# A residual added by VectorE becomes a product with the identity, copied out by ScalarE

## The chip, the core and the metric

The kernel runs on one core of a Trainium2 chip. The metric is the device time of one execution in microseconds; the time before is the median of three runs. The engines are TensorE (PE, with its weight loads as PEld), VectorE (DVE), ScalarE (ACT), GpSimd (POOL) and SyncE (SP), each with its own list of instructions, which wait for each other by semaphores. Matrix products land in PSUM, which has eight banks of 512 f32 words in each of 128 partitions; everything else lies in SBUF.

## What is computed

The reference is a stack of six blocks on `x` of 4096 tokens with 128 channels each, in f32. Each block's result is added to `x`, which is normalised ahead of it:

```python
x = x + _L0_attn_ref(_layernorm(x), ...)   # time mixing, then channel mixing
x = x + _L0_xattn_ref(_layernorm(x), ...)  # causal attention to a context of 77
x = x + _L0_ffn_ref(_layernorm(x), ...)    # experts, two of eight for each token
x = x + _L1_attn_ref(_layernorm(x), ...)   # state space, then a feed-forward layer
x = x + _L1_xattn_ref(_layernorm(x), ...)  # attention
x = x + _L1_ffn_ref(_layernorm(x), ...)    # feed-forward with quantised values
```

Two of these blocks matter here. With `x` in them the normalised input, and `wkv` and `scan` recurrences over the tokens:

```python
# time mixing
h = layer_norm(x, ln1_w, ln1_b)
rwkv = sigmoid(xr @ Wr.T) * wkv(time_decay, time_first, xk @ Wk.T, xv @ Wv.T)
x = x + rwkv @ Wo.T
h = layer_norm(x, ln2_w, ln2_b)
# state space
nx = _layernorm(x, ln1_g, ln1_b)
x2 = x + scan(dt, bt, ct, mixed, gate) @ out_W + out_b
h = _layernorm(x2, ln2_g, ln2_b)
```

## The kernel before

The tokens are cut into 32 batches of 128 tokens. `mem.x` holds the residual stream and `mem.xl` the normalised input of the inner blocks, both with tokens in the partitions, 128 words of channels for each batch. A chunk is four batches, so 512 words of a partition and one PSUM bank; there are eight chunks, two (p = 0 and 1) to a turn, four turns.

Each engine's list of a stage is written by `skewed`: it takes functions with a lag, and in slot n it issues, in the order in which they are given, each function for chunk n + lag. A negative lag thus means that the function comes that many slots behind the chunk's main work, and after the last slot the functions with negative lags drain. The first and last turns are written out; turns between may run in a hardware loop. The counters of the semaphores are kept by `Steps`, which turns a name and a turn into a count to wait for.

Time mixing, in one slot. TensorE: `keys`, `values`, the transposes of the normalised batches, and `out` with lag -2, which multiplies the weighed values `rw` with `WoT` into bank 4 + p (L714). ScalarE: `inverses`, `keeps` (L644 to L653), `keys` (L632), `values`, a copy of the transposes, and `scalar_inner`, which writes the normalised input to `mem.xl` (L268) and counts the semaphore `kept`. VectorE: `past` (two instructions), `residual` with lag -3, the scaling for the norm, `state` (seven instructions) and `weighed` (L538) with lag -1, which makes `rw`. `residual` waits for the output product and for `kept`, adds the bank to `mem.xl` in place (L544), waits for that addition and takes the norm's statistics of the four batches (L329). After all eight chunks the statistics feed the next norm, which starts with small instructions at L198.

The scan of the state space, after its gates. VectorE: `steps_of_time` (lag 1: L1824, L1826), `scan` (L1831, L1833, and L1836, which makes `y` into `yT`) and `residual` (lag -2: L1842 and the statistics). ScalarE: `decays` (L1917), `softplus` (L1908 to L1912) and `scalar_inner` (L268). TensorE: `out`, which waits until the bank is free and for `y`, writes the bias of the output into bank p as a product from one partition (L1959), and adds the four products of `y` with `out_W` (L1961).

Engines issue in order. A wait at the head of an engine's list holds up all behind it.

Of the kernel before, what the change touches and what calls it, by code (L numbers as in the profile page):

```python
# [10 lines left out]
ALU = mybir.AluOpType  # L11
# [402 lines left out]
def time_mix_block(nc, mem, ctx, x_loaded, loaded, rest_loaded, sorted_h):  # L414
# [49 lines left out]
    dx = Steps(sem("residual_dve"), "add0 stats0 add1 stats1", 1)  # L464
# [15 lines left out]
    with nc.Block() as block:  # L480
# [19 lines left out]
        def _(dve):  # L500
# [102 lines left out]
        def _(act):  # L603
            for s in (n1.act, n1.kept, n2.act, ak, av, az, ai, ca):
                act.sem_inc(s.sem, s.credit())
# [55 lines left out]
            skewed(act, NIT, 2, (-1, inverses), (1, keeps), (2, keys), (1, values), (3, lambda it, p: n1.scalar_chunk(act, it, p)),  # L661
# [25 lines left out]
        def _(pe):  # L687
# [159 lines left out]
def attention_block(nc, mem, ctx, layer, v_mask_in, tokens, split):  # L847
# [13 lines left out]

    causal = layer == 0
# [34 lines left out]
    masks = sem("masks")  # L897
    setup = sem("setup") if causal else None
    cleared, padded = sem("cleared"), sem("padded")
    bias_pe, bias_dve = sem("bias_pe"), sem("bias_dve")  # L900
    weights_made = None if causal else sem("ffn_weights")
    rows_loaded = [sem("v_rows0"), sem("v_rows1")]
# [4 lines left out]
    k_split = sem("k_split")  # L907
# [26 lines left out]
    with nc.Block() as block:  # L934
        @block.sync
        def _(sp):
# [5 lines left out]
            sp.wait_ge(cleared, 1)  # L942
# [5 lines left out]
            sp.wait_ge(masks, 16)  # L948
            for p in range(2):
                sp.wait_ge(rows_loaded[p], NIT * ROWS_IN)  # L950

        @block.gpsimd
        def _(pool):
# [5 lines left out]
            pool.wait_ge(masks, 16)  # L959
            pool.memset(prob[:, :, 4 * GS:SPAN], 0.0).then_inc(padded, 1)  # L960
            pool.wait_ge(bias_dve, 2)
# [6 lines left out]
            pool.wait_ge(k_split, 2)  # L968

            def masked(it, n):  # L970
# [7 lines left out]
                pool.wait_ge(rows_loaded[p], it * ROWS_IN + ROWS_IN)  # L978
# [19 lines left out]
        def _(dve):  # L998
# [7 lines left out]
            if causal:  # L1006
                dve.wait_ge(bias_pe, 1)
# [3 lines left out]
            dve.wait_ge(bias_pe, 2)  # L1011
# [4 lines left out]
            dve.wait_ge(k_split, 1)  # L1016
# [27 lines left out]
        def _(act):  # L1044
# [26 lines left out]
            act.wait_ge(k_split, 2)  # L1071
# [38 lines left out]
        def _(pe):  # L1110
# [17 lines left out]
            pe.wait_ge(bias_dve, 1)  # L1128
            pe.matmul(bank(6)[:, C:2 * C], mem.ones[0:1, :], bias_row[0:1, :], start=True, stop=True).then_inc(bias_pe, 1)
            pe.wait_ge(bias_dve, 2)  # L1130
# [9 lines left out]
            pe.wait_ge(padded, 1)  # L1140
            pe.wait_ge(masks, 16)
# [585 lines left out]
def state_space_block(nc, mem, ctx):  # L1727
# [37 lines left out]
    so = Steps(sem("scan_add"), "add0 stats0 add1 stats1", 1)  # L1765
# [14 lines left out]
    with nc.Block() as block:  # L1780
# [7 lines left out]
        def _(dve):  # L1788
# [85 lines left out]
        def _(act):  # L1874
            for s in (n4.act, n4.kept, n5.act, ia, ca, sa, sk, fa):
# [43 lines left out]
            skewed(act, NIT, 2, (1, decays), (2, softplus), (0, lambda it, p: n4.scalar_inner(act, it, p)))  # L1919
# [13 lines left out]
        def _(pe):  # L1933
# [450 lines left out]
```

## Time and profile before

| what | value |
|---|---|
| median of 3 runs | 1233.73 us (1232.64 to 1234.37) |
| profiled execution | 1233.32 us, its span 1231.5 us |
| mean granted TensorE clock | 0.834 |
| VectorE busy | 852.5 us, 69% of the span |
| TensorE busy | 871.4 us, 71% |
| ScalarE busy | 730.6 us, 59% |

The span runs from the first to the last instruction of the profiled execution; its own time is 1.82 us longer. Busy shares are means over stages that have different limits.
### The profile page before, as it was taken

The numbers are of one execution on the slowest core, as the hardware profiler recorded it, in microseconds if no ns is written. First come the engines' busy times: TensorE is split into PE (matmuls) and PEld (weight loads), VectorE is DVE, ScalarE is ACT, GpSimd is POOL, SyncE is SP. The second block draws the span as 40 slices with busy tenths as digits, with TensorE's granted clock in tenths as the row PEclk, the third lists the DMA queues.
The fourth block names the chain that finished last, engine by engine and source line by source line (L and its number), as shares of the span: only waits on it lengthen the run. The fifth ranks groups of instructions, "written<-read, shape, count | busy, mean of one in ns | idle before, by whom it ended". The sixth has DMA issues, their size and how long they took to land. (4 is left out here: it accounts for less than half of the span.)

```text
span 1231.5 us, 24331 instructions
## 1 busy us (share of the span) xinstructions
PE 871.4 (71%) x7376; PEld 608.6 (49%) x7376; DVE 852.5 (69%) x1668; ACT 730.6 (59%) x1257; POOL 408.8 (33%) x456
## 2 busy tenths in 40 slices
PE   2873997589999772099999066678579998394007
PEld 1442676366666662078887033346256776142007
DVE  4999775256666570089998478877877776666994
ACT  3974643567777422088887058734468887277774
POOL 0000002346655167528888200000566665000000
PEclk9985898889999757599999579559879999597558
DMA  8900001101110013245552400000101010000002
GB/s 316 385 30 0 1 0 38 52 23 38 28 37 6 18 62 94 78 132 162 165 162 91 158 1 1 0 0 1 48 22 44 22 42 3 0 0 1 0 0 68
DMA packets 60303, 71.64 MB, mean 58 GB/s; under 512 B 6081, under 2 KB 39297, under 8 KB 60098
## 3 DMA queue, kind: packets, MB, share of 16 engines
q1 hardware_dynamic: 55088, 59.96, 15.9%
q0 software_dynamic: 4992, 10.36, 2.4%
q8 instruction: 39, 0.64, 0.2%
q10 hardware_dynamic: 146, 0.36, 0.1%
q14 instruction: 38, 0.31, 0.1%
HBM read 30.55 MB, written 30.02 MB: 49 GB/s over the span
## 5 line engine op out<-in xcount | busy, mean ns | idle before, releaser
L1024 DVE TENSOR_REDUCE attention<-psum 128x16 f32<-128x1232 f32 x64 | 92.3, 1442 | 101.0 <-PE psum L1155 100.9
L1398 POOL DMA_INDIRECT sorted_y<-experts x92 | 117.2, 1274 | 56.9 <-DVE experts L1528 29.1
L1104 ACT ACTIVATE attention<-psum 128x512 f32<-128x512 f32 x192 | 111.0, 595 | 36.6 <-PE psum L1162 36.1
L1162 PE MATMUL psum<-pack,attention 128*128 128x128 f32 x768 | 113.8, 285 | 6.6 <-ACT attention L1104 1.6
L958 POOL MEMSET attention<- 128x3072 f32 x2 | 5.3, 2660 | 338.6 <-POOLq L480 186.9
L1178 PE MATMUL psum<-attention 128*32 128x128 f32 x3072 | 112.3, 279 | 6.5
L1085 ACT ACTIVATE attention<-attention 128x1232 f32<-128x1232 f32 x64 | 78.9, 1232 | 45.1 <-DVE attention L1027 45.0
L1162 PEld LDWEIGHTS psum<-pack,attention 128*128 128x128 f32 x768 | 83.9, 143 | 30.5 <-issue 16.4
L1027 DVE TENSOR_TENSOR attention<-psum,attention 128x1232 f32<-128x1232 f32 x64 | 92.2, 1441 | 2.9
L1178 PEld LDWEIGHTS psum<-attention 128*32 128x32 f32 x3072 | 74.3, 109 | 38.4 <-ACT attention L1104 24.4
L980 POOL TENSOR_TENSOR attention<-attention 128x384 f32<-128x384 f32 x64 | 64.9, 1014 | 38.2 <-PE psum L1178 38.2
L1688 PE MATMUL psum<-experts_split 128*128 128x512 f32 x184 | 75.2, 409 | 1.0 <-DVE experts_split L1551 0.4
L1392 POOL DMA_INDIRECT sorted_h<-experts x64 | 61.6, 962 | 39.2 <-DVE experts L1465 20.0
L1690 PE MATMUL psum<-experts_split 128*128 128x512 f32 x184 | 72.7, 395 | 0.0
L1689 PE MATMUL psum<-experts_split 128*128 128x512 f32 x184 | 72.5, 394 | 0.0
L2089 PE MATMUL psum<-pack,ffn 128*1 128x128 f32 x5 | 1.8, 352 | 87.5 <-DVE ffn L2074 87.5
L993 POOL TENSOR_TENSOR x_res<-x_res,x_norm 128x128 f32<-128x128 f32 (+1 forms) x64 | 29.3, 458 | 91.7 <-ACT x_norm L1097 91.7
L1633 ACT ACTIVATE experts<-psum,experts 128x512 f32<-128x512 f32 x92 | 56.3, 700 | 2.3 <-PE psum L1690 2.3
L1155 PE MATMUL psum<-scores_split 32*128 32x308 f32 x768 | 46.3, 344 | 12.0 <-POOL scores_split L976 6.5
L239 ACT ACTIVATE rs<-rs 128x32 f32<-128x32 f32 x10 | 2.3, 229 | 81.6 <-DVE rs L208 71.9
L1696 PE MATMUL psum<-pack,experts 128*128 128x128 f32 x92 | 14.8, 286 | 49.0 <-DMA experts<-sorted_h 49.0
L2265 PE MATMUL psum<-ffn 128*128 128x512 f32 x96 | 45.5, 625 | 0.8 <-ACT ffn L2192 0.8
(321 smaller groups left out, 2299.3 us busy)
## 6 DMA issues: line engine op xcount, KB each, us to landing
sorted_h<-time_mix SPq DMA_DIRECT2D x65, 264.0 KB, 3.9
experts<-sorted_h SPq DMA_DIRECT2D x23, 264.0 KB, 3.2
experts<-in_w_moe SPq DMA_DIRECT2D x23, 260.0 KB, 2.7
experts<-in_w_moe SPq DMA_DIRECT2D x23, 256.0 KB, 3.0
attention<-attention SPq DMA_DIRECT2D x16, 154.0 KB
attention<-kv SPq DMA_DIRECT2D x16, 154.0 KB
pack<-in_pack SPq DMA_DIRECT2D x1, 2364.5 KB, 13.3
x_norm<-sorted_y SPq DMA_DIRECT2D x4, 512.0 KB, 5.4
```

What stands on the lines that cost most here:

```text
L980: pool.tensor_tensor(vm[:, n % 2], v_rows[:, p, b], v_mask, ALU.mult).then_inc(g.sem, 1)
L1024: dve.tensor_reduce(by_group(mx[:, n % 2].unsqueeze(2))[:, :, :, 0], scores, AX.X, ALU.max).then_inc(d.sem, 1)
L1027: dve.tensor_tensor(by_group(shifted[:, n % 2]), scores, by_group(mx[:, n % 2].unsqueeze(2).broadcast_to([128, H, S])), ALU.subtract).then ...
L1085: act.activation(prob[:, n % 2, 0:4 * GS], shifted[:, n % 2].rearrange("p h s -> p (h s)"), ACT.Exp, scale=ATT_SCALE).then_inc(a.sem, 1)
L1104: act.activation(pT[:, k], bank(4 + (NK * n + k) % 2), ACT.Copy).then_inc(af.sem, 1)
L1162: last = pe.transpose(bank(4 + (NK * n + k) % 2)[:, grp * T:(grp + 1) * T], prob[:, n % 2, grp * GS + 128 * k:grp * GS + 128 * k + 128], m ...
L1178: last = pe.matmul(bank(6 + n % 2)[rows, at:at + T], lhs[:, k, rows], pT[:, k, grp * T:(grp + 1) * T], start=(k == 0), stop=(k == NK - 1))
L1392: pool.indirect_dma_start(sorted_h, bass.IndirectOffsetOnAxis(slots[:, k, b:b + 1], 0), h_rows[:, b, :], None).then_inc(scattered, 16)
L1398: pool.indirect_dma_start(sorted_y, bass.IndirectOffsetOnAxis(dest[:, n, j:j + 1], 0), y_rows[:, p, j, :], None).then_inc(stored[p], 16)
L1688: pe.matmul(out, w_hi, x_lo, start=start, stop=False)
L1689: pe.matmul(out, w_lo, x_hi, start=False, stop=False)
L1690: return pe.matmul(out, w_hi, x_hi, start=False, stop=stop)
```

## The change

In time mixing and in the state space the residual is no longer added by VectorE. TensorE puts `mem.xl` into the output's bank as a product with the identity matrix, ahead of the output products, which accumulate on it, and ScalarE copies the sum from the bank to `mem.xl`. VectorE takes the statistics alone. In time mixing VectorE's `residual` gets the lag -4 in place of -3, and ScalarE's copy has -3. In the state space ScalarE's copy has the lag -1, its `scalar_inner` moves from lag 0 to 1, and TensorE's `out` issues the bias and the identity product ahead of its wait for `y`. Two semaphores are added for the copies; to make room for them, semaphores of the two attention layers are shared, with the counts of the second layer raised by what the first has left.

```diff
@@ time mixing: semaphores
-    dx = Steps(sem("residual_dve"), "add0 stats0 add1 stats1", 1)
+    ar = Steps(sem("residual_act"), "add0 add1", 1)
+    dx = Steps(sem("residual_dve"), "stats0 stats1", 1)
@@ time mixing: VectorE
             def residual(it, p, final=False):
-                xl = chunk(mem.xl, it, p)
-                dve.wait_ge(po.sem, po.done(it, f"out{p}"))
-                dve.wait_ge(n1.kept.sem, n1.kept.done(it, f"kept{p}"))
-                dve.tensor_tensor(xl, xl, batches(bank(4 + p)), ALU.add).then_inc(dx.sem, 1)
-                dve.wait_ge(dx.sem, dx.done(it, f"add{p}"))
+                dve.wait_ge(ar.sem, ar.done(it, f"add{p}"))
                 for j in range(CH):
                     last = take_stats(dve, mem, it, p * CH + j, mem.xl)
                 last.then_inc(dx.sem, 1)
 
-            skewed(dve, NIT, 2, (1, past), (-3, residual), (3, lambda it, p: n1.vector_chunk(dve, it, p)), (0, state), (-1, weighed))
+            skewed(dve, NIT, 2, (1, past), (-4, residual), (3, lambda it, p: n1.vector_chunk(dve, it, p)), (0, state), (-1, weighed))
@@ time mixing: ScalarE
-            skewed(act, NIT, 2, (-1, inverses), (1, keeps), (2, keys), (1, values), (3, lambda it, p: n1.scalar_chunk(act, it, p)),
+            def residual(it, p, final=False):
+                act.wait_ge(po.sem, po.done(it, f"out{p}"))
+                act.activation(chunk(mem.xl, it, p), batches(bank(4 + p)), ACT.Copy).then_inc(ar.sem, 1)
+
+            skewed(act, NIT, 2, (-1, inverses), (-3, residual), (1, keeps), (2, keys), (1, values), (3, lambda it, p: n1.scalar_chunk(act, it, p)),
                    (0, lambda it, p: n1.scalar_inner(act, it, p)))
@@ time mixing: TensorE
             def out(it, p, final=False):
                 pe.wait_ge(dr.sem, dr.done(it, f"rw{p}"))
-                pe.wait_ge(dx.sem, dx.done(it - 1, f"add{p}"))
+                pe.wait_ge(ar.sem, ar.done(it - 1, f"add{p}"))
+                pe.wait_ge(n1.kept.sem, n1.kept.done(it, f"kept{p}"))
+                pe.matmul(batches(bank(4 + p)), mem.mat("ident"), chunk(mem.xl, it, p), start=True, stop=False)
                 for j in range(CH):
-                    last = pe.matmul(bank(4 + p)[:, j * C:(j + 1) * C], rw[:, p, j * T:(j + 1) * T], mem.mat("WoT"), start=True, stop=True)
+                    last = pe.matmul(bank(4 + p)[:, j * C:(j + 1) * C], rw[:, p, j * T:(j + 1) * T], mem.mat("WoT"), start=False, stop=(j == CH - 1))
                 last.then_inc(po.sem, 1)
@@ state space: VectorE
             def residual(it, p, final=False):
-                xl = chunk(mem.xl, it, p)
-                dve.wait_ge(se.sem, se.done(it, f"out{p}"))
-                dve.wait_ge(n4.kept.sem, n4.kept.done(it, f"kept{p}"))
-                dve.tensor_tensor(xl, xl, bt(bank(p)), ALU.add).then_inc(so.sem, 1)
-                dve.wait_ge(so.sem, so.done(it, f"add{p}"))
+                dve.wait_ge(ar.sem, ar.done(it, f"add{p}"))
@@ state space: ScalarE
-            skewed(act, NIT, 2, (1, decays), (2, softplus), (0, lambda it, p: n4.scalar_inner(act, it, p)))
+            def residual(it, p, final=False):
+                act.wait_ge(se.sem, se.done(it, f"out{p}"))
+                act.activation(chunk(mem.xl, it, p), bt(bank(p)), ACT.Copy).then_inc(ar.sem, 1)
+
+            skewed(act, NIT, 2, (1, decays), (-1, residual), (2, softplus), (1, lambda it, p: n4.scalar_inner(act, it, p)))
@@ state space: TensorE
             def out(it, p, final=False):
-                pe.wait_ge(so.sem, so.done(it - 1, f"add{p}"))
+                pe.wait_ge(ar.sem, ar.done(it - 1, f"add{p}"))
+                pe.matmul(bank(p), mem.ones[0:1, :], biases, start=True, stop=False)
+                pe.wait_ge(n4.kept.sem, n4.kept.done(it, f"kept{p}"))
+                pe.matmul(bt(bank(p)), mem.mat("ident"), chunk(mem.xl, it, p), start=False, stop=False)
                 pe.wait_ge(sd.sem, sd.done(it, f"y{p}"))
-                pe.matmul(bank(p), mem.ones[0:1, :], biases, start=True, stop=False)
@@ attention, the pattern of its semaphores
+    def shared(name):
+        if layer == 0:
+            mem.attention_sems[name] = sem(name)
+        return mem.attention_sems[name]
-    masks = sem("masks")
+    masks = shared("masks")
-            pool.wait_ge(masks, 16)
+            pool.wait_ge(masks, 16 * layer + 16)
```

## Rows read from the trace of the kernel before

**Rows 1.** The page: its first line and the granted clock in 40 slices.

```profile
span 1231.5 us, 24331 instructions
...
PEclk9985898889999757599999579559879999597558
```

**Rows 2.** Busy time by stretch: length, each engine, granted clock, DMA share, GB/s.

```profile
36.56:110.80 74.24, 50.84 (x162) 27.57 (x161) 73.44 (x128) 56.77 (x107) 0.00 (x0) 0.86 0.39 142
106.41:113.14 6.73, 4.15 (x16) 3.56 (x16) 5.87 (x18) 0.77 (x2) 0.00 (x0) 0.50 0.00 0
775.67:814.35 38.68, 28.74 (x72) 15.95 (x71) 32.73 (x64) 20.93 (x44) 0.00 (x0) 0.50 0.00 0
770.00:780.00 10.00, 8.08 (x20) 4.56 (x20) 9.24 (x13) 9.84 (x21) 0.00 (x0) 0.50 0.00 0
826.00:830.00 4.00, 4.00 (x21) 3.03 (x21) 3.22 (x8) 1.29 (x3) 0.00 (x0) 0.88 0.00 0
```

**Rows 3.** VectorE's timeline in time mixing: start, length, line, tiles, [idle before].

```profile
61.76 0.68 DVE L544 TENSOR_TENSOR x_norm<-x_norm,psum 128x512 f32<-128x512 f32 x1
62.48 0.87 DVE L329 BATCH_NORM_STATS2 bn<-x_norm 128x6 f32<-128x128 f32 x4
63.27 1.10 DVE L247 TENSOR_SCALAR time_mix<-x_res,mean,rs 128x128 f32<-128x128 f32 x4
```

**Rows 4.** VectorE's timeline at the end of time mixing.

```profile
106.41 0.69 DVE L538 TENSOR_TENSOR time_mix<-time_mix 128x512 f32<-128x512 f32 x1
...
111.36 0.69 DVE L544 TENSOR_TENSOR x_norm<-x_norm,psum 128x512 f32<-128x512 f32 x1 [0.50 <-PE psum L714]
112.08 0.87 DVE L329 BATCH_NORM_STATS2 bn<-x_norm 128x6 f32<-128x128 f32 x4
```

**Rows 5.** TensorE's timeline in time mixing: products of 512 columns, output products.

```profile
81.29 1.81 PE L696 MATMUL psum<-hT,time_mix 128*128 128x512 f32 x2
82.94 1.02 PE L697 MATMUL psum<-hT,time_mix 128*128 128x512 f32 x2
83.80 1.02 PE L696 MATMUL psum<-hT,time_mix 128*128 128x512 f32 x2
...
90.53 1.05 PE L714 MATMUL psum<-pack,time_mix 128*128 128x128 f32 x8
...
107.15 4.17 PE L714 MATMUL psum<-pack,time_mix 128*128 128x128 f32 x16 [5.41 <-DVE time_mix L538]
```

**Rows 6.** ScalarE's timeline in one slot of time mixing.

```profile
79.61 0.63 ACT L657 ACTIVATE time_mix<-time_mix 128x512 f32<-128x512 f32 x1 [0.42 <-DVE time_mix L530]
...
82.75 0.63 ACT L644 ACTIVATE time_mix<-time_mix 128x512 f32<-128x512 f32 x1 [1.84 <-DVE time_mix L513]
...
85.89 0.58 ACT L632 ACTIVATE time_mix<-psum 128x512 f32<-128x512 f32 x1
```

**Rows 7.** TensorE's timeline in the scan: bias and output products, first and last.

```profile
771.90 2.07 PE L1959 MATMUL psum<-rows,ones 1*128 1x512 f32 x2 [11.47 <-DVE state_space L1836]
773.90 2.08 PE L1961 MATMUL psum<-pack,state_space 128*128 128x128 f32 x8
775.90 2.07 PE L1959 MATMUL psum<-rows,ones 1*128 1x512 f32 x2
...
812.24 2.08 PE L1961 MATMUL psum<-pack,state_space 128*128 128x128 f32 x8
```

**Rows 8.** VectorE's timeline in the scan: an addition, the last y, the end.

```profile
780.08 0.68 DVE L1842 TENSOR_TENSOR x_norm<-x_norm,psum 128x512 f32 x1
780.90 1.00 DVE L329 BATCH_NORM_STATS2 bn<-x_norm  x4
...
808.83 0.69 DVE L1836 TENSOR_TENSOR state_space<-state_space 128x512 f32<-128x512 f32 x1
...
815.07 0.87 DVE L329 BATCH_NORM_STATS2 bn<-x_norm 128x6 f32<-128x128 f32 x4
```

**Rows 9.** ScalarE's timeline in the scan, its longest wait in a slot.

```profile
789.78 0.72 ACT L1917 ACTIVATE state_space<-state_space 128x508 f32<-128x508 f32 x1 [2.98 <-DVE state_space L1824]
```

More of the change, by code:

```diff
@@ L603, in _ @@
         def _(act):
-            for s in (n1.act, n1.kept, n2.act, ak, av, az, ai, ca):
+            for s in (n1.act, n1.kept, n2.act, ak, av, az, ai, ar, ca):
                 act.sem_inc(s.sem, s.credit())
@@ L941, in _ @@
                 sp.wait_ge(context.act.sem, context.act.done(NIT - 1, "v1"))
-            sp.wait_ge(cleared, 1)
+            sp.wait_ge(cleared, layer + 1)
             with sp.Fori(0, NIT) as it:
@@ L947, in _ @@
                         sp.dma_start(v_rows[r0:r1, p, :, k, :], chunk(vals, it, p)[s:s + r1 - r0]).then_inc(rows_loaded[p], 16)
-            sp.wait_ge(masks, 16)
+            sp.wait_ge(masks, 16 * layer + 16)
             for p in range(2):
-                sp.wait_ge(rows_loaded[p], NIT * ROWS_IN)
+                sp.wait_ge(rows_loaded[p], (layer + 1) * NIT * ROWS_IN)
         @block.gpsimd
@@ L958, in _ @@
             pool.memset(v_rows[:, :, :, :, :], 0.0).then_inc(cleared, 1)
-            pool.wait_ge(masks, 16)
+            pool.wait_ge(masks, 16 * layer + 16)
             pool.memset(prob[:, :, 4 * GS:SPAN], 0.0).then_inc(padded, 1)
-            pool.wait_ge(bias_dve, 2)
+            pool.wait_ge(bias_dve, 2 * layer + 2)
             with pool.Fori(0, NIT) as it:
@@ L967, in _ @@
                 pool.wait_ge(context.act.sem, context.act.done(NIT - 1, "v1"))
-            pool.wait_ge(k_split, 2)
+            pool.wait_ge(k_split, 2 * layer + 2)
             def masked(it, n):
@@ L977, in masked @@
                                    mask, ALU.mult).then_inc(g.sem, 1)
-                pool.wait_ge(rows_loaded[p], it * ROWS_IN + ROWS_IN)
+                pool.wait_ge(rows_loaded[p], (it + layer * NIT) * ROWS_IN + ROWS_IN)
                 pool.wait_ge(ef.sem, n_of(ef, it, "O", n - 2))
@@ L1006, in _ @@
             if causal:
-                dve.wait_ge(bias_pe, 1)
+                dve.wait_ge(bias_pe, 2 * layer + 1)
                 dve.tensor_tensor(bias_row[0:1, :], mem.row("bo0"), bank(6)[0:1, 0:C], ALU.add).then_inc(bias_dve, 1)
@@ L1010, in _ @@
                 dve.tensor_copy(bias_row[0:1, :], mem.row("bo1")).then_inc(bias_dve, 1)
-            dve.wait_ge(bias_pe, 2)
+            dve.wait_ge(bias_pe, 2 * layer + 2)
             dve.tensor_copy(bias[:, :], bank(6)[:, C:2 * C]).then_inc(bias_dve, 1)
             norm.vector_pass(dve)
-            dve.wait_ge(k_split, 1)
+            dve.wait_ge(k_split, 2 * layer + 1)
             dve.tensor_tensor(k_lo, kT, k_hi, ALU.subtract).then_inc(k_split, 1)
@@ L1070, in _ @@
                 act.activation(k_hi.bitcast(F32R), kT, ACT.Copy).then_inc(k_split, 1)
-            act.wait_ge(k_split, 2)
+            act.wait_ge(k_split, 2 * layer + 2)
             def query_highs(it, p):
@@ L1127, in _ @@
                 pe.sem_inc(bias_pe, 1)
-            pe.wait_ge(bias_dve, 1)
+            pe.wait_ge(bias_dve, 2 * layer + 1)
             pe.matmul(bank(6)[:, C:2 * C], mem.ones[0:1, :], bias_row[0:1, :], start=True, stop=True).then_inc(bias_pe, 1)
-            pe.wait_ge(bias_dve, 2)
+            pe.wait_ge(bias_dve, 2 * layer + 2)
             with pe.Fori(0, NIT) as it:
@@ L1139, in _ @@
                 pe.wait_ge(setup, 2)
-            pe.wait_ge(padded, 1)
-            pe.wait_ge(masks, 16)
+            pe.wait_ge(padded, layer + 1)
+            pe.wait_ge(masks, 16 * layer + 16)
             def score(it, n):
@@ L1764, in state_space_block @@
     sd = Steps(sem("scan_dve"), "state0 gated0 y0 state1 gated1 y1", 1)
-    so = Steps(sem("scan_add"), "add0 stats0 add1 stats1", 1)
+    ar = Steps(sem("scan_add"), "add0 add1", 1)
+    so = Steps(sem("scan_stats"), "stats0 stats1", 1)
     bias_pe, bias_act = sem("bias_pe"), sem("bias_act")
@@ L1874, in _ @@
         def _(act):
-            for s in (n4.act, n4.kept, n5.act, ia, ca, sa, sk, fa):
+            for s in (n4.act, n4.kept, n5.act, ia, ca, sa, sk, ar, fa):
                 act.sem_inc(s.sem, s.credit())
@@ L1966, in _ @@
             skewed(pe, NIT, 2, (0, out))
[L1967 removed]
+            pe.wait_ge(ar.sem, ar.done(NIT - 1, "add1"))
             def hidden(it, p):
```

9 lines of the change are left out of this document (4 added, 5 removed).

## The prediction

> **What bounds the kernel now.** I read the page first: the profiled execution spans 1231.5 us and took 1233.32 us, so 1.82 us lie around the span and stay as they are [rows 1]. The median of the three runs is 1233.73, so the profiled run is 0.41 us below it, and a sum made against it holds for the median within 0.03%. The line of the granted clock on that page says that TensorE runs at one level in some stages and at half of it in others; what it was in each stage matters below.
>
> The change touches two stages, so I asked for the busy time of each engine in those two stretches [rows 2]. In the loop of time mixing, 36.56 to 110.80 us, VectorE is busy 73.44 of 74.24 us. It has no gaps there: an instruction taken from VectorE ahead of the last few is worth its whole pitch. In the last 6.7 us of the stage (106.41 to 113.14) VectorE is busy 5.87 us and TensorE runs at 0.50. In the scan of the state space, 775.67 to 814.35 us, VectorE is busy 32.73 of 38.68 us and TensorE 28.74, all of it at 0.50, which is the 1.2 GHz level. So VectorE leads there as well, but TensorE is close behind it, at half clock.
>
> Then I read VectorE's timeline around L544 and L1842, the additions that go, and at the end of each stage [rows 3, 4, 8]; TensorE's timeline for what its products cost at either clock [rows 5, 7]; and ScalarE's idle time, since it takes the copy [rows 6, 9].
>
> **Time mixing, ahead of the drain.** L544 starts at 61.76, the statistics that follow it at 62.48, the next stage's instruction at 63.27 [rows 3]. The addition costs 0.72 of pitch, the four statistics 0.79, together 1.51. VectorE's list gives the residual a lag of -4 in place of -3. Before the product of chunk 6 is released (L538 at 106.41), five residuals of 1.51 stood (chunks 0 to 4); after it four times the statistics alone (chunks 0 to 3). That is 7.55 against 3.16 us: 4.4 us earlier.
>
> ScalarE pays for that with one Copy of 128x512 out of PSUM a chunk; the same shape is L632, 0.58 us [rows 6]. In a full slot ScalarE waits 0.42 us ahead of L657 and 1.84 ahead of L644, both times for VectorE. The slot loses 0.72 us and gains about 0.55 of work, so some 1.0 us of waiting is left, and the copy is hidden. If that cover were gone, each us over it would be paid in each of the six slots that have a residual. The copy asks for the output product of three chunks back, which TensorE ended in the slot before; nothing queues behind it that VectorE wants soon.
>
> TensorE pays one more f32 product of 128x512, two instructions, with the identity. Such a product has a pitch of 0.86 at full clock (82.94 to 83.80) and 1.65 at half (81.29 to 82.94) [rows 5]. The bias row of the scan, as wide but from one partition, has 2.0 at half clock [rows 7]. At half clock I take 1.8, in the middle, with 1.65 and 2.0 as bounds. Inside the loop it is hidden: TensorE is busy 50.84 of 74.24 us [rows 2], and the eight products add 7 to 14.
>
> **Time mixing, the drain.** Here it is not hidden. The identity product is written behind the wait for rw, so it can't run ahead. Before, L538 of chunk 6 started at 106.41, the last output product ended at 107.15 + 4.17 = 111.32, the addition began at 111.36, the statistics at 112.08, and the stage ended at 112.95 [rows 4, 5]. From L538 to the end of TensorE's work it was 4.91 us. After TensorE's end the old tail was 1.63 us; the new one is a copy and the statistics, 0.04 + 0.58 + 0.05 + 0.87 = 1.54, equal within 0.1. What counts is TensorE: from L538 0.74 us to its start, then twice (identity + output). The four output products of a chunk cost 1.05 at full clock and 2.07 at half (4.17 for two chunks) [rows 5]. At half clock that is 0.74 + 2 x (1.8 + 2.05) = 8.4, so 3.5 us worse; at full clock 0.74 + 2 x (0.86 + 1.05) = 4.6, 0.3 better. The clock may rise inside this work, as it does in the trace during products of 128 rows in 826 to 830 us (0.88) [rows 2]. I take the middle, 1.6 us worse. Time mixing in all: -4.4 + 1.6 = -2.8 us, between -0.9 and -4.7.
>
> **The scan of the state space.** VectorE loses five additions ahead of the last y (chunks 0 to 4; in the loop each has a pitch of 0.82, from 780.08 to 780.90) [rows 8]: 4.1 us. If VectorE went on setting the pace, y of chunk 7 would end at 808.83 + 0.69 - 4.1 = 805.4; an output at full clock 1.05, the copy 0.65 with its waits, the statistics 0.9: the stage would end at 808.0 in place of 815.07 + 0.87 = 815.94, a gain of 7.9. The old tail had both the wait for TensorE and the additions of chunks 5, 6 and 7 in it.
>
> But TensorE gets one more product there too. At half clock a chunk is now bias 2.0 (771.90 to 773.90), identity 1.8, output 2.0 (773.90 to 775.90) [rows 7], 5.8 us, bounds 5.65 and 6.0. The change writes bias and identity ahead of the wait for y, so TensorE doesn't wait for much any more: the first output still ends near 775.9 - 2.0 + 0.05 = 773.95 (its bias and identity go ahead of y), and seven more chunks of 5.8 end at 814.55. With 1.55 for copy and statistics the stage ends at 816.1, which is 0.2 later than before. So at half clock TensorE becomes the bound and eats all of the gain; at full clock a chunk of it is half of that, 2.9 us, and VectorE decides. ScalarE's inner scaling moves one slot ahead, and its copy stands before softplus of three chunks on; ScalarE waits up to 2.98 us a slot for VectorE ahead of L1917 [rows 9], more than the 0.6 that it takes on, so I cost both at nothing; without that cover they cost 0.6 a chunk.
>
> Which clock it will be the trace doesn't settle. In 770 to 780 us TensorE was busy 8.08 of 10 us and the granted clock was 0.50, with half of its time in the bias row from one partition; in 826 to 830, with products of 128 rows alone, it was 0.88 [rows 2]. The new stream has two thirds of its time in 128-row products, so it lies between the two. The Trainium skill, page "TensorE: Matmul & The Clock Gate", part 1 on the clock gate, says that the throttled state is the default and that activity releases it; by that alone the scan's stream would have run at full clock already. The trace disagrees: 0.50 with 8.08 of 10 us busy. I take the middle of +0.2 and -7.9: -3.9 us.
>
> The rest of the diff (semaphores that two attention layers share, counts raised by the layer) adds no instruction and changes no order: nothing, in both directions.
>
> **Sum.** -2.8 - 3.9 = -6.7 against 1233.32: 1226.6 us, 0.6% less than before.
>
> **Rivals.** First, *TensorE at half clock takes both stages*: -0.9 and +0.2 make -0.7, 1232.6 us, no change. For it speaks that both stretches run at 0.50 today [rows 2]; against it, that the added products are of the kind under which the clock came back. The same time comes out if ScalarE lacks the room in time mixing; against that stands its waiting of 2.26 us a slot.
>
> Second, *TensorE at full clock in both*: -4.7 and -7.9, 1220.7 us. The rows of 826 to 830 speak for it, those of 770 to 780 against it. It is the result that the Trainium skill's rule on the clock gate, the same page and part, would give here.
>
> Third, on the other side, *a wait per chunk in TensorE's new queue*. Its identity product waits for ScalarE's kept, which now stands behind the copy of the output of two chunks before and behind softplus. TensorE in order then holds up the output, the copy, softplus and so VectorE. The stage is as long as before at a chunk of 5.78 us on TensorE; the whole is slower by 0.2%, 2.5 us, when time mixing gives only 0.9 and the chunk is over 6.26, that is with over 0.46 of waiting in each. With 0.7 of it (6.5), the stage ends at 773.95 + 45.5 + 1.55 = 821.0, 5.1 later, and the whole takes 1237.5. Against it: ScalarE's idle time [rows 9].
>
> **How the numbers follow.** The middle case has a chance of 0.55 (1223.5 to 1230.5), half clock 0.22 (1230.5 to 1235), full clock 0.13 (1219 to 1223.5), the wait 0.10 (1235 to 1240). A measurement of this kernel tells 0.2%, about 2.5 us, from no change. Faster by more than that: all of the middle, all of full clock, and a little of half clock, which starts below 1231.3: 0.70. Within it 0.20, slower 0.10. The range leaves out the wait and half of full clock: 1221.5 to 1234.
>
> **What would show it.** L544 and L1842 are gone from VectorE, with eight copies on ScalarE at 0.58 to 0.6 each; L538 of chunk 6 starts near 102.0; in time mixing VectorE still has no gaps up to there, then waits for TensorE in the drain; in the scan the granted clock is above 0.50 for part of the time, and VectorE's slots shrink by about 0.8 us. I am wrong if VectorE or ScalarE waits in the loop of time mixing, if the scan's TensorE has gaps behind kept, or if the clock stays at one level in both stages.

## The result and the profile after

The changed kernel takes 1220.5 us, the median of five runs (1219.3 to 1225.32); the kernel before, on the same chip, 1232.64. The ratio is 0.9903 with a 95% interval of 0.9881 to 0.9924, so it is faster by about 1%. The forecast was 1226.6 us with a range from 1221.5 to 1234: the direction held, and the time lies 1.0 us below the range. The profiled execution took 1220.69 us, and its span is 12.6 us shorter than before [rows 1]. The page's first line and the granted clock in 40 slices:

```profile
span 1218.9 us, 24365 instructions
...
PEclk9995898889999857599999569689789999597558
```

**Where the time went.** Line L198 is the first instruction of the small sums behind the statistics, once in each stage that ends in a norm; I use its starts as milestones, and call such a start the norm of the stage. VectorE's timeline after, around the four that matter (start, length, line, tiles, [idle before]):

```profile
26.79 1.23 DVE L511 TENSOR_TENSOR_SCAN time_mix<-time_mix 128x516 f32<-128x516 f32 x1 [5.34 <-ACT time_mix L629]
110.11 0.21 DVE L198 TENSOR_TENSOR bn_sums<-bn 128x32 f32<-128x32 f32 x1 [0.19 <-DVE bn L329]
709.21 0.21 DVE L198 TENSOR_TENSOR bn_sums<-bn 128x32 f32<-128x32 f32 x1 [0.96 <-PEq L1346]
805.62 0.21 DVE L198 TENSOR_TENSOR bn_sums<-bn 128x32 f32<-128x32 f32 x1 [0.16 <-DVE bn L329]
```

The first row is the first scan of time mixing, L511; the other three are L198. The same four stood at 27.80, 113.14, 711.75 and 816.10 in the kernel before. The differences between neighbours, with the start and the end of the span, give the stages:

| stretch | before | after | difference | forecast |
|---|---|---|---|---|
| start to the first scan of time mixing | 27.80 | 26.79 | -1.01 | 0 |
| time mixing, from its first scan to its norm | 85.34 | 83.32 | -2.02 | -2.8 (-0.9 to -4.7) |
| from there to the norm ahead of the state space | 598.61 | 599.10 | +0.49 | 0 |
| state space, norm to norm | 104.35 | 96.41 | -7.94 | -3.9 (+0.2 to -7.9) |
| from there to the end of the span | 415.4 | 413.3 | -2.1 | 0 |

The state space gave twice what was forecast. 2.6 us (-1.01, +0.49, -2.1) come from stretches in which the change adds and removes no instruction; there it alters the counts of the attention layers' semaphores alone.

**Time mixing.** Busy time of each engine after, by stretch (length, PE, PEld, DVE, ACT, POOL, granted clock, DMA share, GB/s), first the loop, then the drain; it answers to [rows 2]:

```profile
36.56:101.02 64.46, 50.23 (x156) 25.74 (x154) 63.98 (x106) 57.02 (x109) 0.00 (x0) 0.92 0.44 159
...
101.02:110.11 9.09, 6.62 (x20) 4.36 (x20) 4.59 (x20) 2.46 (x5) 0.00 (x0) 0.64 0.01 2
```

In the loop VectorE is busy 63.98 of 64.46 us, still without gaps, with ScalarE now at 57.02: the copy is hidden. In the drain, the last chunks behind the loop, VectorE is idle half of the time. Its timeline there, which answers to [rows 4] (L539 was L538):

```profile
101.02 0.69 DVE L539 TENSOR_TENSOR time_mix<-time_mix 128x512 f32<-128x512 f32 x1
...
106.22 0.87 DVE L329 BATCH_NORM_STATS2 bn<-x_norm 128x6 f32<-128x128 f32 x4 [2.35 <-ACT x_norm L660]
109.05 0.87 DVE L329 BATCH_NORM_STATS2 bn<-x_norm 128x6 f32<-128x128 f32 x4 [1.96 <-ACT x_norm L660]
```

TensorE's timeline there, which answers to [rows 5] (L715 is the identity product, L717 the output products):

```profile
101.77 2.08 PE L715 MATMUL psum<-x_norm,pack 128*128 128x512 f32 x2 [2.98 <-DVE time_mix L539]
103.64 1.92 PE L717 MATMUL psum<-pack,time_mix 128*128 128x128 f32 x8
105.34 1.91 PE L715 MATMUL psum<-x_norm,pack 128*128 128x512 f32 x2
107.05 1.33 PE L717 MATMUL psum<-pack,time_mix 128*128 128x128 f32 x8
```

And ScalarE's, whose copies answer to the copy in [rows 6]:

```profile
105.59 0.60 ACT L660 ACTIVATE x_norm<-psum 128x512 f32<-128x512 f32 x1 [3.27 <-PE psum L717]
108.42 0.60 ACT L660 ACTIVATE x_norm<-psum 128x512 f32<-128x512 f32 x1 [2.24 <-PE psum L717]
```

L539 of chunk 6 starts 5.39 us earlier than before, of which 1.01 was there already at the first scan: 4.4 come from the loop, as forecast. (From the first scan to this instruction it takes 74.20 to 74.24 us in the changed kernel and in every run below that has the change in time mixing, and 78.59 to 78.61 in the three kernels that have not.) From there to L198 it was 6.73 us and is 9.09: 2.4 are given back, since the chain identity, output, copy, statistics now runs twice in a row, three of its four products (an identity product, or the four output products of a chunk) at about 1.9 to 2.1 us. How dear the drain is hangs on the granted clock: with the same code it takes 9.09 to 9.18 us at 0.63 to 0.64 (here, e4, e6, e10) and 7.75 to 7.89 at 0.78 (e1, e3, e5).

**The scan.** VectorE's timeline after, which answers to [rows 8] (L1833 was L1824, L1845 makes `y`):

```profile
772.60 0.69 DVE L1845 TENSOR_TENSOR state_space<-state_space 128x512 f32<-128x512 f32 x1
774.16 0.69 DVE L1833 SCALAR_TENSOR_TENSOR state_space<-state_space 128x512 f32<-128x512 f32 x1 [0.88 <-ACT state_space L1917]
...
788.86 0.69 DVE L1845 TENSOR_TENSOR state_space<-state_space 128x512 f32<-128x512 f32 x1 [0.26 <-DVE state_space L1842]
789.47 0.87 DVE L329 BATCH_NORM_STATS2 bn<-x_norm  x4
...
793.97 0.69 DVE L1845 TENSOR_TENSOR state_space<-state_space 128x512 f32<-128x512 f32 x1 [0.23 <-DVE state_space L1842]
...
802.02 0.69 DVE L1845 TENSOR_TENSOR state_space<-state_space 128x512 f32<-128x512 f32 x1
...
804.59 0.87 DVE L329 BATCH_NORM_STATS2 bn<-x_norm 128x6 f32<-128x128 f32 x4 [0.33 <-ACT x_norm L1926]
```

The last `y` starts at 802.02 in place of 808.83, 6.81 earlier; 2.54 of that was there at the norm ahead of the stage, so VectorE gained 4.27 up to there. From the last `y` to L198 it was 7.27 us and is 3.60: 3.67 more. TensorE's timeline, which answers to [rows 7] (L1967 bias, L1969 identity, L1972 output):

```profile
775.23 1.73 PE L1972 MATMUL psum<-pack,state_space 128*128 128x128 f32 x8
...
778.90 1.05 PE L1972 MATMUL psum<-pack,state_space 128*128 128x128 f32 x8
779.89 1.12 PE L1967 MATMUL psum<-rows,ones 1*128 1x512 f32 x2
781.25 1.12 PE L1969 MATMUL psum<-x_norm,pack 128*128 x2 [0.25 <-ACT x_norm L268]
784.21 2.08 PE L1972 MATMUL psum<-pack,state_space 128*128 128x128 f32 x8 [1.84 <-DVE state_space L1845]
...
790.09 1.91 PE L1972 MATMUL psum<-pack,state_space 128*128 128x128 f32 x8
...
795.80 1.69 PE L1972 MATMUL psum<-pack,state_space 128*128 128x128 f32 x8
...
802.77 1.16 PE L1972 MATMUL psum<-pack,state_space 128*128 128x128 f32 x8
```

And the busy time and granted clock in four stretches of the scan:

```profile
766.90:776.60 9.70, 9.31 (x21) 4.98 (x22) 8.50 (x11) 8.97 (x18) 0.00 (x0) 0.50 0.00 0
776.60:783.50 6.90, 5.53 (x19) 2.39 (x18) 5.65 (x12) 6.26 (x13) 0.00 (x0) 0.99 0.00 0
783.50:797.00 13.50, 12.79 (x30) 7.21 (x31) 12.23 (x26) 11.87 (x24) 0.00 (x0) 0.50 0.00 0
797.00:807.00 10.00, 6.83 (x28) 3.41 (x26) 9.06 (x30) 3.63 (x9) 0.00 (x0) 0.99 0.00 1
```

These rows explain the size. The clock goes to and fro: 0.50, full, 0.50, full, where it was 0.50 throughout before. In the first half-clock stretch the second output starts 2.63 us behind its `y` (775.23 and 772.60); by the fourth, with a full stretch between them, it is down to 0.74 (784.21 and 783.47). In the second half-clock stretch the outputs start 5.88 and 5.71 us apart (784.21, 790.09, 795.80), as the forecast had it (5.8), and TensorE falls behind VectorE, whose `y` come 5.39 and 5.11 apart (783.47, 788.86, 793.97). But it has fallen behind by only about one microsecond when the clock comes back: the output follows its `y` by 0.74, 1.23 and 1.83 us. In the full stretch a chunk takes TensorE about 3.1 us, it catches up and waits for VectorE again (802.77 follows `y` of 802.02 by 0.75). So little of the lag reaches VectorE ahead of the drain (a wait of 0.29 us for softplus, at 779.73, behind a copy that had waited 1.05 for its output), and the drain itself falls in a full stretch.

ScalarE shows the new wait of the stage. Its timeline ahead of VectorE's wait of 0.88 us at 774.16, with the copy in front of softplus (which ends with L1917). The copy itself did not wait here; ScalarE is busy 8.97 us of the 9.70 from 766.90 on:

```profile
771.47 0.60 ACT L1926 ACTIVATE x_norm<-psum 128x512 f32<-128x512 f32 x1
...
773.27 0.63 ACT L1917 ACTIVATE state_space<-state_space 128x512 f32<-128x512 f32 x1
```

Where ScalarE had waited up to 2.98 us for VectorE in a slot [rows 9], it now waits 2.76 for the last output and at most 1.05 for one ahead of it.

### The profile page after: what moved, and what is told of

The parts are those of the page before. It is cut to its first block and busy times, and to the rows that moved or that the text cites. A ratio compares the mean times of both kernels' runs of the same rounds, so it can differ in the third digit from the quotient of the medians.

```text
span 1218.9 us, 24365 instructions
## 1 busy us (share of the span) xinstructions
PE 878.7 (72%) x7408; PEld 610.5 (50%) x7408; DVE 840.5 (69%) x1652; ACT 737.6 (61%) x1273; POOL 408.5 (34%) x456
## 5 line engine op out<-in xcount | busy, mean ns | idle before, releaser
L1170 PEld LDWEIGHTS psum<-pack,attention 128*128 128x128 f32 x768 | 84.0, 143 | 31.0 <-issue 16.5
L1163 PE MATMUL psum<-scores_split 32*128 32x308 f32 x768 | 46.4, 344 | 11.8 <-POOL scores_split L984 6.5
L984 POOL TENSOR_TENSOR scores_split<-x_norm,pack 128x308 fp32r<-128x308 f32 x64 | 45.6, 712 | 0.0
```

The costliest lines, as they stand in the source:

```text
L1170: last = pe.transpose(bank(4 + (NK * n + k) % 2)[:, grp * T:(grp + 1) * T], prob[:, n % 2, grp * GS + 128 * k:grp * GS + 128 * k + 128], m ...
```

## The experiments

Each run is read by its ratio to the kernel before, and by two stretches of its trace with the milestones above: time mixing (85.34 before, 83.32 after) and the state space (104.35 and 96.41). Medians of the kernel before beside them: 1234.11 (e1 to e4), 1234.1 (e5 to e8), 1233.54 (e9 to e11).

### Each part alone

e1 keeps the change in time mixing and puts the scan back as it was; e2 the reverse. The edits are those of the diff above, reversed for one stage.

> The changed kernel with the state space put back as it was before; time mixing keeps the change. Theory (each stage gains by itself; outside the two stages nothing is gained but what the clock happens to do): time mixing ends 2.0 us earlier counted from its first scan, the scan of the state space takes 51.6 us again, and the time lies 2 to 4 us under the kernel before. Rival (the 2.7 us that the changed trace shows outside the two stages belong to the change, by way of the shared semaphores): the time lies 4.5 us or more under the kernel before, though only 2.0 us of it come from the stage.

> The changed kernel with time mixing put back as it was before; the state space keeps the change. Theory: the scan takes 43.5 to 44.5 us as in the changed kernel, and the time lies 8 to 10 us under the kernel before. Rival (the scan gained because the shift by time mixing put it into a luckier stretch of the clock): the scan takes 46 us or more and the gain is 5 us or less.

e1: 1227.79 us, 0.995 (0.9934 to 0.9966); time mixing 81.95, the state space 103.77. e2: 1223.96 us, 0.9928 (0.9903 to 0.9953); 85.33 and 96.32. By the stretches each part acts in its own stage and nearly leaves the other alone: -3.4 and -0.6, and 0.0 and -8.0. The larger part is the scan's. The scan did not gain by being shifted into a luckier stretch of the clock, as e2's rival has it: its stage starts 2.2 us later in e2 and 3.2 us earlier in e8 than in the changed kernel, and takes 96.32 to 96.41 in all three. By the medians e1 gains 6.3 us, over the 2 to 4 that were expected and as much as its rival asked for (4.5 or more, out of the shared semaphores). Its trace shows no such gain: outside the two stages the profiled execution is 0.9 us longer than before. But that execution (1230.38) is the second slowest of its five runs, which spread over 4.1 us, so what the faster ones gained outside the stages is not shown. By the medians e2 gains 10.2, just over the 8 to 10 expected, and the two parts add up to 16.5 us, more than both together give (12.1 in the changed kernel, 13.5 in e7, which differs from it by one order of issue). So medians here tell the parts apart by some 4 us and no better; the stretches do it to a few tenths.

### What the identity product does to the clock

e3 leaves the identity product out of the scan: the residual is missing from the output there.

```diff
-                pe.matmul(bt(bank(p)), mem.mat("ident"), chunk(mem.xl, it, p), start=False, stop=False)
```

> In the scan the identity product is left out, so ScalarE copies out the output without the residual; the residual of that block is missing from the result. TensorE's chunk is bias and output again, 4.0 us at half clock. Theory A (the identity product is what brings the clock back, and so pays for itself): the granted clock stays at 0.50 through the scan, VectorE keeps its pace of about 5.2 us a slot all the same, and the stage ends within 1.5 us of the changed kernel, on either side. Theory B (TensorE's added work still costs time in the scan): the stage is over 2 us shorter than in the changed kernel.

1222.68 us, 0.9909 (0.9891 to 0.9926); the state space 97.57. The stage does less than the changed kernel and takes 1.2 us longer. Busy time and clock of its scan, in one stretch:

```profile
770.00:810.00 40.00, 29.58 (x75) 16.66 (x74) 33.81 (x82) 28.07 (x56) 0.00 (x0) 0.50 0.00 0
```

And its last statistics, on VectorE's timeline:

```profile
804.52 0.87 DVE L329 BATCH_NORM_STATS2 bn<-x_norm 128x6 f32<-128x128 f32 x4 [1.89 <-ACT x_norm L1926]
```

The clock stays at 0.50 all through, and the drain waits 1.89 us for the last copy, where the changed kernel waits 0.33. From the first `y` to the last e3 is the faster one, 33.01 us against 33.41; from the last `y` to the norm it takes 5.16 against 3.60. So the identity product costs VectorE 0.4 us in the loop, gives 1.6 back in the drain by the clock that comes with it, and pays for itself. The totals (0.9909 and 0.9903) are too close to show that; the stretches do.

e4 issues the identity product twice a chunk, and e5 the bias row twice.

```diff
+                pe.matmul(bt(bank(p)), mem.mat("ident"), chunk(mem.xl, it, p), start=True, stop=True)   # e4
+                pe.matmul(bank(p), mem.ones[0:1, :], biases, start=True, stop=True)                     # e5
```

> In the scan the identity product is issued twice, once ahead of the bias row, which overwrites it. At half clock a chunk of TensorE is 7.6 us, at full clock 3.8, against VectorE's slot of 5.2. Theory A (the clock comes back under a stream of products of 128 rows without gaps): the granted clock is well above 0.50 in the scan, more of it than in the changed kernel, and the time is 0 to 3 us over the changed kernel. Theory B (half clock holds, and TensorE was merely hidden): eight chunks of 7.6 set the stage, and the time is 13 to 17 us over the changed kernel.

> In the scan the bias row, a product from one partition, is issued twice, the first one overwritten by the second; the identity product stands once. At half clock a chunk of TensorE is 2.0 + 2.0 + 1.8 + 2.0 = 7.8 us, 0.2 more than with the identity twice. Theory A (it is products of 128 rows that bring the clock back, rows from one partition don't): the granted clock stays at 0.50 for most of the scan, TensorE sets its pace, and the stage is 5 to 17 us longer than in the changed kernel. Theory C (any work without gaps brings it back): the stage looks like that with the identity twice, 3 to 4 us longer than in the changed kernel, with the clock at 1.0 for most of it.

e4: 1223.89 us, 0.9912 (0.9896 to 0.9929); the state space 99.82, 3.4 over the changed kernel. e5: 1229.71 us, 0.9973 (0.996 to 0.9986); 103.58, 7.2 over. Both add a product of 512 columns to each chunk. The 3.4 lie just over the 0 to 3 us that were expected of e4, the 7.2 within the 5 to 17 of e5. Busy time and clock in e4, first its half-clock stretch, then the rest of the scan:

```profile
767.00:777.00 10.00, 9.62 (x17) 4.08 (x18) 6.55 (x9) 6.51 (x13) 0.00 (x0) 0.50 0.00 0
777.00:803.00 26.00, 23.31 (x76) 10.16 (x77) 22.65 (x44) 22.88 (x47) 0.00 (x0) 1.00 0.00 0
```

And in e5, the same:

```profile
765.00:784.00 19.00, 18.46 (x37) 9.29 (x38) 14.66 (x22) 13.64 (x28) 0.00 (x0) 0.50 0.00 0
784.00:791.00 7.00, 7.00 (x23) 3.32 (x22) 4.30 (x9) 6.19 (x13) 0.00 (x0) 0.95 0.00 0
791.00:801.00 10.00, 9.55 (x24) 5.29 (x22) 9.20 (x19) 7.48 (x15) 0.00 (x0) 0.53 0.00 0
```

Twice the identity: half clock up to 777, then full for all of the 26 us. What e4 loses it loses in the half-clock stretch, where VectorE waits 4.18 us for softplus behind a copy that waits 3.37 for TensorE. Twice the bias: half clock for 19 us in which TensorE is busy 18.46, and half again later. While the clock is at 0.50, e5's TensorE needs some 7.5 us a chunk and sets the pace, which is the first rival's mechanism at work: VectorE is busy only 14.66 of those 19 us and waits 2.18 and 2.28 us for softplus. The two runs differ also in the order of the products in a chunk; that the kind of product and not the order makes the difference is the likelier reading, since e3, without any identity product, stays at 0.50.

### What issuing ahead is worth

e6 moves the bias and the identity product of the scan behind the wait for `y`.

```diff
                 pe.wait_ge(ar.sem, ar.done(it - 1, f"add{p}"))
-                pe.matmul(bank(p), mem.ones[0:1, :], biases, start=True, stop=False)
                 pe.wait_ge(n4.kept.sem, n4.kept.done(it, f"kept{p}"))
-                pe.matmul(bt(bank(p)), mem.mat("ident"), chunk(mem.xl, it, p), start=False, stop=False)
                 pe.wait_ge(sd.sem, sd.done(it, f"y{p}"))
+                pe.matmul(bank(p), mem.ones[0:1, :], biases, start=True, stop=False)
+                pe.matmul(bt(bank(p)), mem.mat("ident"), chunk(mem.xl, it, p), start=False, stop=False)
```

> In the scan bias and identity product go back behind the wait for y; all else as in the changed kernel. Theory A (issuing them ahead of y is what hides TensorE's added work): after y a chunk needs 5.8 us at half clock or 2.9 at full, the output comes late for ScalarE's copy and so for softplus, and the last chunk pays all of it; the stage is 2 us longer at full clock and up to 7.5 at half. Rival (the order doesn't matter, since TensorE has room): within 1 us of the changed kernel.

1235.51 us, 1.0011 (1.0001 to 1.002): all of the gain is gone. The state space takes 110.42, 14.0 over the changed kernel and 6.1 over the kernel before. The waits in its scan (us in total, times, longest):

```profile
ACT x_norm L1926 <- PE psum L1972: 20.8, 6, 5.5
DVE state_space L1833 <- ACT state_space L1917: 11.2, 5, 4.6
DVE bn L329 <- ACT x_norm L1926: 6.7, 2, 4.6
```

Bias, identity and output now stand behind `y`, ScalarE's copy waits for them with softplus behind it, and VectorE's next step waits for softplus. The third rival has the same chain from the output on, but starts it at `kept`; here no product waits for `kept`, the waits are for `y`. The 14.0 us are far more than the 2 to 7.5 that were expected: a miss.

e9 takes the kernel before and issues its bias row ahead of the wait for `y`, with VectorE's addition kept.

```diff
                 pe.wait_ge(so.sem, so.done(it - 1, f"add{p}"))
-                pe.wait_ge(sd.sem, sd.done(it, f"y{p}"))
                 pe.matmul(bank(p), mem.ones[0:1, :], biases, start=True, stop=False)
+                pe.wait_ge(sd.sem, sd.done(it, f"y{p}"))
```

> The kernel before with one edit: in the scan the bias row goes ahead of the wait for y. VectorE keeps its additions in both stages. Theory (the gain of the scan comes from VectorE's five additions and the tail, and issuing ahead only keeps TensorE out of the way): the loop goes at VectorE's old pace, the tail loses one bias row of 2.0 us at half clock, so the scan is 1.5 to 2.5 us shorter than before. Rival (issuing ahead is the larger part of the gain by itself): 4 us or more.

1233.18 us, 0.9995 (0.9985 to 1.0004): no change, a miss. (Its stage is 1.6 us longer in the profiled execution, but ahead of the first `y`; from there to the norm it takes 44.86 us, and 44.95 in the kernel before.) The wait of the bias row in the scan, from the view of waits, first before, then in e9 (L1958 was L1959):

```profile
PE psum L1959 <- DVE x_norm L1842: 9.9, 5, 3.1
...
PE psum L1958 <- DVE x_norm L1842: 11.8, 5, 3.0
```

In five of the eight chunks it was the bank, and not `y`, that the bias row waited for before. In e9 TensorE reaches the bias earlier and then stands there for the bank, which VectorE's addition of two chunks before frees; that addition is behind `y` in VectorE's list. The `y` come at the same distances as before (774.69, 778.60, 783.00, 789.14, 796.26 against 771.15, 775.07, 779.47, 785.62, 792.74). So neither part of the change in the scan works alone: issuing ahead needs a bank that is free early, which ScalarE's copy provides (e9), and the copy without issuing ahead leaves the stage 6.1 us longer than before (e6). The Trainium skill, page "Perfetto Trace Analysis", section "Matmuls", has independent groups of products rotate through different banks, so that the emptying of one overlaps the products of the next. Both kernels rotate over two banks; e9's 11.8 us show that the overlap also hangs on where the emptying stands in its engine's list.

### The drains

e7 issues time mixing's identity product ahead of the wait for `rw`. e8 leaves the last two chunks of time mixing to VectorE's addition, as before the change, without an identity product.

```diff
# e7
-                pe.wait_ge(dr.sem, dr.done(it, f"rw{p}"))
                 pe.wait_ge(ar.sem, ar.done(it - 1, f"add{p}"))
                 pe.wait_ge(n1.kept.sem, n1.kept.done(it, f"kept{p}"))
                 pe.matmul(batches(bank(4 + p)), mem.mat("ident"), chunk(mem.xl, it, p), start=True, stop=False)
+                pe.wait_ge(dr.sem, dr.done(it, f"rw{p}"))
# e8
+    def by_vector(it):
+        return isinstance(it, int) and it == NIT - 1
...
+                if by_vector(it):
...
+                    dve.tensor_tensor(xl, xl, batches(bank(4 + p)), ALU.add).then_inc(ar.sem, 1)
```

> In time mixing the identity product goes ahead of the wait for rw, as the scan has it. Theory (in the drain TensorE's two chunks in a row set the end of the stage, and the first identity product stands in it): the stage ends 0.9 to 1.9 us earlier than in the changed kernel, counted from the last y of the loop. Rival (the clock decides, and earlier work spread out leaves it at half): the gain is under 0.5 us.

> In time mixing the last two chunks are added by VectorE as before, the first six as in the changed kernel. Theory: the loop keeps its gain of 4.4 us, and the drain takes 6.7 us from L538 of chunk 6 as before in place of 9.1, so the stage ends 2.4 us earlier than in the changed kernel. Rival (TensorE's clock in the drain makes up for it): the gain is under 1 us.

e7: 1220.61 us, 0.9902 (0.9885 to 0.9919); time mixing 82.19, 1.1 less than the changed kernel. The stretch up to the next milestone is 599.97 in place of 599.10, which takes 0.9 of it back, and nothing is left in the total. Some 0.5 of the 0.9 lie in the stage right behind the norm, and fit the clock granted there. Both kernels are at half clock there, and it comes back at 128.0 us in e7 and at 128.1 in the changed kernel: 19.1 us behind the norm in place of 18.0. Over all the traces of this case, this stage takes between 86.98 us (clock back 16.7 behind the norm, e5) and 88.63 (20.0, e1), the longer the later the clock comes back, to within some 0.3 us. So a gain ahead of such a stretch can be lost in it; this is read from the traces, no run changes the clock alone.

e8: 1217.93 us (1217.69 to 1218.79), 0.9877 (0.9861 to 0.9893), the lowest ratio of all; every run of it is below every run of e7 on the same chip. Time mixing takes 80.57, 2.75 less than in the changed kernel, and the clock comes back at 124.7 us, 17.2 behind the norm, so nothing of it is lost behind. The end of VectorE's drain in e8:

```profile
101.10 0.68 DVE L542 TENSOR_TENSOR time_mix<-time_mix 128x512 f32<-128x512 f32 x1
...
103.95 0.69 DVE L549 TENSOR_TENSOR x_norm<-x_norm,psum 128x512 f32<-128x512 f32 x1
...
106.38 0.87 DVE L329 BATCH_NORM_STATS2 bn<-x_norm 128x6 f32<-128x128 f32 x4
107.44 0.22 DVE L198 TENSOR_TENSOR bn_sums<-bn 128x32 f32<-128x32 f32 x1 [0.19 <-DVE bn L329]
```

L549 is the addition. From the product of chunk 6 to L198 it takes 6.34 us in place of 9.09. This is a gain of 2.75 us where 2.4 were expected. In the drain VectorE has the time for an addition, and TensorE hasn't the time for a product.

e10 puts ScalarE's copy in the scan behind softplus, against the 0.88 us wait; e11 is e8 and e10 together.

```diff
-            skewed(act, NIT, 2, (1, decays), (-1, residual), (2, softplus), (1, lambda it, p: n4.scalar_inner(act, it, p)))
+            skewed(act, NIT, 2, (1, decays), (2, softplus), (-1, residual), (1, lambda it, p: n4.scalar_inner(act, it, p)))
```

> The changed kernel with one edit: in the scan ScalarE's copy stands behind softplus in its slot, not ahead of it. Theory (the wait of 0.88 us that VectorE has in the changed kernel ahead of its third slot, and the 0.29 after it, are softplus held up by the copy's wait for TensorE): both waits go, and the scan is 0.5 to 1.3 us shorter than in the changed kernel. Rival (softplus is late for another reason, or the time is lost again in the tail): no change within 0.3 us.

> The changed kernel with VectorE adding the last two chunks of time mixing and, in the scan, the copy behind softplus. Theory: the gains add, so the time lies 2.5 to 4.5 us under the changed kernel, at about 1216 to 1218 us where the kernel before takes 1233 to 1234. Rival: the clock's stretches move and take part of it back, as happened behind time mixing with the identity product ahead.

e10: 1221.55 us, 0.9899 (0.988 to 0.9918); the state space 96.57, so nothing gained. Its VectorE shows both halves:

```profile
773.80 0.69 DVE L1833 SCALAR_TENSOR_TENSOR state_space<-state_space 128x512 f32<-128x512 f32 x1 [0.21 <-ACT state_space L1917]
...
805.02 0.87 DVE L329 BATCH_NORM_STATS2 bn<-x_norm 128x6 f32<-128x128 f32 x4 [1.52 <-ACT x_norm L1926]
```

The wait for softplus falls from 0.88 to 0.21, and the wait for the last copy grows from 0.33 to 1.52. Counted from the norm ahead, the last `y` comes 1.0 us earlier, but the last output 0.3 later: the clock comes back at 800.9 there in place of 797.1, and TensorE is still behind. That is the rival of e10's expectation, the time lost again in the tail. e11: 1219.91 us, 0.9888 (0.9865 to 0.9911); time mixing 80.34, the state space 96.57: no better than e8, and over the 1216 to 1218 that were expected.

## Why the prediction was right and wrong

**The loop of time mixing** held: 4.4 us forecast, 4.4 found, VectorE without gaps, the copy hidden. **Its drain** held within its bounds: +1.6 forecast as the middle of -0.3 and +3.5, +2.4 found, with three of four products near half clock. In all -2.0 against -2.8; e1, e3 and e5, with the same code there and the clock at 0.78 in the drain, give 81.95 to 82.13, which is -3.2 to -3.4, and e4, e6 and e10, at 0.63 to 0.64 like the changed kernel, 83.37 to 83.40.

**The step that failed is the scan's clock: "I take the middle of +0.2 and -7.9: -3.9 us".** That term measured -7.9. Its full-clock end was well worked out: VectorE gained 4.27 up to the last `y` (4.1 forecast), the drain 3.67 (3.8 forecast). Of the half-clock end the chunk of 5.8 us is in the rows (5.88 and 5.71), but no run held half clock all through with such a chunk, so the +0.2 itself is not shown. The clock did come out between the two ends, 0.50 in 23 of 40 us. What failed was to make that a time by the middle, as if half of the time at half clock cost half of the 8.1 us between them. The price isn't linear in the clock: a lag of TensorE costs nothing until it reaches VectorE, through the copy and softplus. The half-clock stretches built up 1.9 and 1.1 us, of which 0.29 reached VectorE, each full one gave them back, and the drain, where a lag is paid in full, fell into a full stretch. e4 and e5, whose longer chunks build up more, show it reaching VectorE: waits of 4.18, and of 2.18 and 2.28 us. e3 shows what a drain at half clock costs: 1.6 us behind the last `y`, 1.2 on the stage, though it does less.

**ScalarE costed at nothing** missed by a little. The wait of 2.98 us that was to cover the copy [rows 9] belongs to the slots in which VectorE has additions and statistics to do; in the one ahead of 774.16 it has none, ScalarE has no time to spare, and VectorE waits 0.88 us. With the 0.29 these are 1.17. A gap of 0.80 us ("issue") that VectorE had ahead of L1824 at 788.95 in the kernel before is not there after, which pays for two thirds of it. That is luck and not forecast: in e1, with VectorE's old list in the scan, the gap is 0.34. So the 4.27 near the 4.1 is in part luck too. e10 shows that removing the wait there doesn't shorten the stage.

**The rest at nothing** missed by 2.6 us. The change alters no instruction of those stretches except for the attention layers' semaphores. From the milestone behind the scan to the end, kernels with the same code there took 413.1 to 415.8 us (e2 413.15, e3 415.35, e5 415.8). So this stretch varies from kernel to kernel by more than the 2.1 us in question. A third of it goes with the clock that the scan leaves behind: the first stage of the stretch (to the next L198) takes 50.65 us before, where the clock comes back 10.9 us behind the norm, and 49.98 after, where it does at 8.6. Over all the traces it is 49.92 to 50.01 at 8.4 to 8.7 us (seven kernels), 50.23 at 9.6 (e9) and 50.58 to 51.00 at 10.8 to 11.6 (the kernel before, e1, e3, e5, e6). The forecast had no term for what a stage's clock does to the next one. The first stretch takes 26.75 to 28.07 us in the kernels with the change or a part of it, so the 27.80 before and the 26.79 after lie within its own spread. The cause of what remains, some 1.5 us in the last stages, is left open, and with it why the time fell just below the range: with the stages alone (-2.0 and -7.9) it would have been 1223.4 in the profiled execution.

**The rivals.** Half clock in both (1232.6): it did not come; e5 shows its mechanism with a longer stream. Full clock in both (1220.7) gave the number that was measured, but not for its reason: the drain of time mixing ran at 0.64, the scan at 0.50 for 23 of 40 us, and part of the gain lies elsewhere. By the Trainium skill's rule on the clock gate, page "TensorE: Matmul & The Clock Gate", part 1, activity releases the throttle; e4 agrees from 777 us on, and e5's 18.46 busy of 19.00 us at 0.50 disagrees. The wait per chunk (1237.5) did not come either: it asked for over 0.46 us of waiting for `kept` in each chunk, and between the first `y` and the last TensorE waits for it once, 0.25 us (L1969 at 781.25). A wait per chunk of another kind, for `y`, is what e6 builds, and the kernel lands at 1235.51.

## What to carry to other kernels

When a stage's price depends on a clock that goes to and fro, don't interpolate between the two ends: follow the lag from chunk to chunk, ask whether it reaches the engine that leads, and price the drain by itself. Look also at the stage behind: what a stage gains can be lost there if the clock comes back no earlier (e7). A product can be issued ahead of its data only if its bank is free by then, so look first at who empties the bank and what stands ahead of that in the list. What pays in a loop may cost in its drain, where the relieved engine is idle: treat the last chunks apart, as e8 does (2.75 us).

## What the runs showed of the hardware that was not expected

TensorE can be busy 18.46 of 19.00 us and stay at a granted clock of 0.50, with two bias rows from one partition, one identity product and the output products in each chunk (e5); with a second identity product in its place the clock was 1.00 from 777 us on (e4), and with none it was 0.50 for all 40 us (e3). So a product that adds work shortened the stage by 1.2 us (97.57 without it, 96.41 with it).
